# Two raw-weight buffers ahead of the attention, and the order of work at the key stage, the first transposes and the last tile

### What is the reference?

```python
def _L0_attn_ref(x, ...):        # linear attention over a memory M, 8 of 32 heads are distinct
    sig_q = elu(x @ Wq.T + bq) + 1
    out = (sig_q @ M) / (sig_q . z + EPS)      # per head
    return repeat(out, 4) @ Wo.T
def _L0_xattn_ref(latents, context, Wq, Wk, Wv, Wo):   # 16 batches, 64 latents + 64 context rows
    h = concatenate([context, latents], axis=1)
    q = latents @ Wq             # 512 -> 32 heads x 128
    k, v = h @ Wk, h @ Wv        # 4 key heads, 8 query heads for each
    out = softmax(q k^T / sqrt(128)) v
    return out @ Wo
def _L0_ffn_ref(h, router_weight, router_bias, expert_bias):
    scores = softmax(h @ router_weight.T + router_bias)      # 64 experts
    w = the 8 largest of scores, the rest zero
    return h * w.sum() + w @ expert_bias
x = x + _L0_attn_ref(layernorm(x), ...)
x = x + _L0_xattn_ref(layernorm(x), ctx, ...)
x = x + _L0_ffn_ref(layernorm(x), ...)        # x is (16, 64, 512) float32
```

### Which lines change?

Query pairs 3 and 5 get their raw weights in the space of `probs`, which the attention uses later; the other pairs keep `wq_raw`, and each load waits for the last reader of its own buffer. The last vlat tile is written to bank 0 in place of bank 3. The order of the splits and sums on ScalarE and VectorE is another in the pairs ahead of the attention: `summed_high` and `summed_low` are divided in an outer and an inner part. In the first stage two of the three filler transposes before the second context tile go, and tiles 2 and 3 are transposed three matmuls earlier. In the last tile the copies of the transposed rows come ahead of a scaling of rows, the negated maximum is taken by one reduction, and twelve filler transposes stand before the last transpose of weights.

```diff
@@ banks
+            if (kind, i) == ("vlat", NT - 1):
+                return bank[0]
@@ raw weights
+        def early_odd(p):
+            return isinstance(p, int) and p in range(KPAIRS + 1, LEAD, 2)
         def raw_weights(p):
+            if early_odd(p):
+                return probs[:, :, :, :].rearrange("p b (k j) n -> p (b k) (j n)", j=2)
             return k_raw if isinstance(p, int) and p == 1 else wq_raw[:, :, :]
@@ SyncE
+            load_pair(KPAIRS)
             for p in range(LEAD):
-                load_pair(p + 2)
+                if p != 1:
+                    load_pair(max(p + 2, KPAIRS + 1))
@@ TensorE
-            spin(3)
+            spin(1)
...
-                if (t, c) == (0, 3):
+                if (t, c) == (1, 2):
                     context_transposes(1)
-                early = t == 0 and c < 2
+                early = c < 2
...
             def product_4(p):
-                pe.wait_ge(q_summed, 7 * p[0] + 2)
+                pe.wait_ge(q_summed, 7 * p[0] + 2 if follows(p[0], 1) else 1)
             def product_5(p):
+                if not follows(p[0], 1):
+                    pe.wait_ge(q_summed, 2)
...
                 if p == 0:
-                    pe.wait_ge(mm_act, mm_act_count(mm("vlat", 7)))
                     pe.wait_ge(sig_lo, 2 * NT)
...
             expert_mix(NT - 2)
+            spin(12)
             expert_weights(NT - 1)
@@ ScalarE
                 if t == 6:
-                    summed_high(1, 1)
+                    outer_high(1, 1)
+            act.wait_ge(mm_done, mm("vlat", NT - 1) + 1)
             t_high(1)
+            t_high(2)
+            save_latent_values(NT - 1)
             for p in range(LEAD + 1):
-                if p == 0:
-                    t_high(2)
                 copy_1(p)
                 if p == 0:
                     t_high(3)
+                    inner_high(1, 1)
...
-                if p < LEAD:
+                if p < LEAD - 1:
                     direct_high(p + 2, p % 2)
+                elif p == LEAD:
+                    direct_high(p + 1, (p + 1) % 2)
...
+            save_last_xn()
             scale_rows(NT - 2)
-            save_last_xn()
@@ VectorE
-            summed_low(1, 1)
+            outer_low(1, 1)
             t_low(1)
+            t_low(2)
             for p in range(LEAD + 1):
-                if p:
+                if 0 < p < LEAD:
                     direct_low(p + 1, (p + 1) % 2)
+                if p == 0:
+                    sum_11(p)
                 sum_u2(p)
-                if p == 0:
-                    t_low(2)
-                if p < LEAD:
-                    sum_11(p)
+                if p == LEAD:
+                    direct_low(p + 1, (p + 1) % 2)
                 if p == 0:
                     t_low(3)
+                elif p < LEAD:
+                    sum_11(p)
                 if p < LEAD:
                     if p:
-                        summed_low(p + 1, (p + 1) % 2)
+                        outer_low(p + 1, (p + 1) % 2)
                     sum_u3(p)
                     sum_21(p)
+                    inner_low(p + 1, (p + 1) % 2)
                     sum_22(p)
...
+                if e == NT - 1:
+                    nc.vector.tensor_reduce(top[:, r, 1, 0:1], logits, axis=AX, op=ALU.max, negate=True)\
+                        .then_inc(e_max_ready, 1)
+                    settled(nc.vector.max(top[:, r, 0, :], logits))
```

More of the change, by code:

```diff
@@ L272, in decoder_layer @@
         wq_loaded = sem("wq_loaded")
+        wq_early = sem("wq_early")
         wo_loaded = sem("wo_loaded")
@@ L489, in load_pair @@
             def load_pair(p):
-                sp.wait_ge(form_lo, 4 * p if follows(p, 3) else 4)
-                sp.dma_start(wq_raw[:, :, :], wq_rows[:, :, bass.ds((p - KPAIRS) * (2 * P), 2 * P)])\
-                  .then_inc(wq_loaded, 16)
+                rows = wq_rows[:, :, bass.ds((p - KPAIRS) * (2 * P), 2 * P)]
+                if follows(p, LEAD + 1):
+                    sp.wait_ge(form_lo, 4 * p)
+                elif p <= KPAIRS + 1:
+                    sp.wait_ge(form_lo, 4)
+                else:
+                    sp.wait_ge(form_lo, 4 * (p - 1))
+                if early_odd(p):
+                    sp.dma_start(raw_weights(p), rows).then_inc(wq_early, 16)
+                else:
+                    sp.dma_start(raw_weights(p), rows).then_inc(wq_loaded, 16)
             def store_keys(p):
@@ L901, in _ @@
                 pe.wait_ge(tr_used, tr("latent", t) + 1)
+                if t == NT - 1:
+                    pe.wait_ge(tr_used, tr("latent", NT - 2) + 1)
                 values(mm("vlat", t), wkv2, xn_cols, t)
@@ L1081, in step @@
                 if first_step:
+                    pe.wait_ge(mm_act, mm_act_count(mm("vlat", NT - 1)))
                     pe.wait_ge(tr_used, tr("latent", NT - 1) + 1)
@@ L1189, in direct_high @@
             def direct_high(p, slot):
+                if early_odd(p):
+                    act.wait_ge(wq_early, 16 * ((p - KPAIRS + 1) // 2))
+                elif follows(p, LEAD):
+                    act.wait_ge(wq_loaded, 16 * (p - 2))
+                elif follows(p, 2):
+                    act.wait_ge(wq_loaded, 16 * (p // 2 + 1))
                 if follows(p, 2):
-                    act.wait_ge(wq_loaded, 16 * p)
                     act.wait_ge(q_done, 7 * p - 7)
@@ L1203, in scale_keys, with outer_high @@
                 act.wait_ge(k_scaled, p + 1)
-            def summed_high(p, slot):
+            def outer_high(p, slot):
                 act.wait_ge(form_summed, 4 * p + 1)
@@ L1209, in summed_high, with inner_high @@
                 high(form_dst(slot, 0, S1), raw_pair(p, 1)).then_inc(form_hi, 1)
+            def inner_high(p, slot):
                 act.wait_ge(form_summed, 4 * p + 4)
                 high(form_dst(slot, 0, S2), raw_pair(p, 0)).then_inc(form_hi, 1)
+            def summed_high(p, slot):
+                outer_high(p, slot)
+                inner_high(p, slot)
             def copy_1(p):
@@ L1378, in t_high @@
                 high(t_block((T2, 3, T4, T1)[r], 0), sums[:, (1, 2, 3, 0)[r], :, :]).then_inc(t_hi, 1)
-            for t in range(NT):
+            for t in range(NT - 1):
                 save_latent_values(t)
@@ L1765, in direct_low, with outer_low @@
                 low(form_dst(slot, 1, A11), raw_weights(p)[:, :, 0:P], form_dst(slot, 0, A11)).then_inc(form_lo, 1)
-            def summed_low(p, slot):
+            def outer_low(p, slot):
                 dve.wait_ge(form_hi, 4 * p + 2)
@@ L1771, in summed_low, with inner_low @@
                 low(form_dst(slot, 1, S1), raw_weights(p)[:, :, P:2 * P], form_dst(slot, 0, S1)).then_inc(form_lo, 1)
+            def inner_low(p, slot):
                 dve.wait_ge(form_hi, 4 * p + 4)
                 low(form_dst(slot, 1, S2), raw_weights(p)[:, :, 0:P], form_dst(slot, 0, S2)).then_inc(form_lo, 1)
+            def summed_low(p, slot):
+                outer_low(p, slot)
+                inner_low(p, slot)
             def sum_into(dst, left, k_bank):
@@ L1794, in sum_11 @@
                 if not follows(p, 1):
+                    dve.wait_ge(q_copied, 1)
                     dve.wait_ge(t_lo, 2)
@@ L1803, in sum_u3 @@
                 dve.wait_ge(q_done, 7 * p + 4)
-                dve.wait_ge(q_summed, 7 * p + 1)
+                dve.wait_ge(q_summed, 7 * p + 2)
                 sum_into(u3[:, :], u2[:, :], bank[2][:, :])
@@ L1926, in expert_max @@
                                                            in1=rout_b, op0=ALU.mult, op1=ALU.add))
-                settled(nc.vector.max(top[:, r, 0, :], logits))
-                nc.vector.tensor_scalar(top[:, r, 1, 0:1], top[:, r, 0, 0:1], -1.0, None, ALU.mult)\
-                    .then_inc(e_max_ready, 1)
+                if e == NT - 1:
+                    nc.vector.tensor_reduce(top[:, r, 1, 0:1], logits, axis=AX, op=ALU.max, negate=True)\
+                        .then_inc(e_max_ready, 1)
+                    settled(nc.vector.max(top[:, r, 0, :], logits))
+                else:
+                    settled(nc.vector.max(top[:, r, 0, :], logits))
+                    nc.vector.tensor_scalar(top[:, r, 1, 0:1], top[:, r, 0, 0:1], -1.0, None, ALU.mult)\
+                        .then_inc(e_max_ready, 1)
                 nc.vector.match_replace(rest, top[:, r, 0, :], logits, TAKEN).then_inc(e_rest_ready, 1)
```

### Where does the old version spend its time?

The page is one execution under the profiler, slowest core; times in us unless marked ns, Lnnn a source line. Parts: engine busy times, 40 slices in busy tenths (PEclk is TensorE's granted clock), DMA queues, the critical chain, the costliest instruction groups (busy, mean ns, idle before and its releaser), DMA issues.

```text
span 697.5 us, 11041 instructions
## 1 busy us (share of the span) xinstructions
PE 687.2 (99%) x3560; PEld 579.3 (83%) x3560; DVE 520.5 (75%) x1098; ACT 351.1 (50%) x1047; POOL 133.8 (19%) x136
## 2 busy tenths in 40 slices
PE   8999999999999999999999999999999999999996
PEld 7888888888878788888888888888888888788884
DVE  3774966778877888677678876767877657878887
ACT  4454845455443454454346643555635435755543
POOL 0296000000512232022020220210202000322321
PEclk9999999999999999999999999999999999999998
DMA  9996240001325557433342733423643414231101
GB/s 329 371 351 245 67 145 1 1 0 46 121 76 193 184 160 251 142 122 106 107 152 68 233 105 105 150 84 103 191 143 113 141 41 129 77 115 61 46 32 60
DMA packets 70605, 90.14 MB, mean 129 GB/s; under 512 B 4192, under 2 KB 48480, under 8 KB 70560
## 3 DMA queue, kind: packets, MB, share of 16 engines
q1 hardware_dynamic: 65632, 81.71, 35.7%
q10 hardware_dynamic: 4928, 7.87, 3.1%
HBM read 62.29 MB, written 27.26 MB: 128 GB/s over the span
## 4 chain that ended last, share of the span: by engine, by line
PE 93%; DVE 3%; ACT 2%; POOL 1%; issue 1%; ACTq 0%; DVEq 0%; POOLq 0%
PE bank L978 24%; PE bank L907 23%; PE bank L727 13%; PE bank L1091 8%; PE bank L881 6%; PE bank L1147 6%; PE bank L1121 4%; PE bank L718 2%; PE bank L1047 1%; PE bank L846 1%; PE bank L768 1%; PE bank L812 1%; DVE forms L1566 1%; PE bank L802 1%; PE bank L750 0%
## 5 line engine op out<-in xcount | busy, mean ns | idle before, releaser
L978 PE MATMUL bank<-regA,oT 128*128 128x512 f32 x762 | 180.2, 391 | 0.2 <-DVE oT L1566 0.2
L978 PEld LDWEIGHTS bank<-regA,oT 128*128 128x128 f32 x762 | 142.0, 188 | 29.6 <-DVE oT L1566 0.4
L1474 ACT ACTIVATE probs<-bank,negmax 128x128 f32<-128x128 f32 x256 | 89.9, 377 | 42.8 <-DVE negmax L2007 42.8
L907 PE MATMUL bank<-xnT,forms 128*128 128x512 f32 x432 | 108.8, 396 | 0.5 <-DVE qbuf L1776 0.4
L907 PEld LDWEIGHTS bank<-xnT,forms 128*128 128x128 f32 x432 | 79.0, 188 | 17.6 <-DVE qbuf L1776 1.9
L907 PE MATMUL bank<-regC,forms 128*128 128x512 f32 x324 | 83.8, 397 | 1.6 <-DVE qbuf L1776 0.9
L1181 ACT CAST oT<-bank 128x512 fp32r<-128x512 f32 (+1 forms) x66 | 37.7, 573 | 79.5 <-PE bank L1147 76.5
L907 PEld LDWEIGHTS bank<-regC,forms 128*128 128x128 f32 x324 | 59.0, 188 | 13.4 <-DVE regC L1566 1.3
L1181 ACT CAST pT<-bank 128x512 fp32r<-128x512 f32 x64 | 34.6, 593 | 66.9 <-PE bank L1121 66.7
L727 PE MATMUL bank<-regC,xnT 128*128 128x512 f32 x256 | 68.0, 396 | 0.0
L648 POOL TENSOR_TENSOR diff<-wq_raw 128x256 f32<-128x256 f32 x17 | 13.4, 786 | 283.3 <-DVE forms L1566 283.3
(11 more groups left out here) (195 smaller groups left out, 1058.8 us busy)
## 6 DMA issues: line engine op xcount, KB each, us to landing
q_dram<-qbuf SPq DMA_DIRECT2D x32, 512.0 KB, 3.2
qbuf<-q_dram SPq DMA_DIRECT2D x31, 512.0 KB, 4.8
raw<-in_L_xattn_Wo SPq DMA_DIRECT2D x4, 2048.0 KB, 10.5
wq_raw<-in_L_xattn_Wq SPq DMA_DIRECT2D x16, 512.0 KB, 4.1
raw<-in_L_attn_Wo SPq DMA_DIRECT2D x6, 1024.0 KB, 8.9
k_ring<-keys_dram SPq DMA_DIRECT2D x32, 128.0 KB, 3.5
v_raw<-vals_dram SPq DMA_DIRECT2D x64, 64.0 KB, 3.4
resid<-in_x SPq DMA_DIRECT2D x4, 512.0 KB, 11.6
```

The lines of the kernel that those rows point to most:

```text
L907: last = nc.tensor.matmul(k_bank[:, :], forms[:, p[1], a, i, c, :], right(b)[:, c, :], start=j == 0, stop=j == 5)
L978: last = nc.tensor.matmul(bank[7][:, :], oT[:, a, h, :], wo[:, b, h, :], start=h == 0 and i == 0, stop=h == GH - 1 and i == 2)
L1474: last = nc.scalar.activation(probs[:, bb, p, :], bank[bb][:, p * P:(p + 1) * P], ACT.Exp, bias=negmax[:, bb, p:p + 1], accum_out=rowsum[: ...
```

### What were the times without the change?

| what | value |
|---|---|
| time, median of 3 runs | 699.2 us (698.98 to 699.37) |
| profiled execution | 699.29 us, its span 697.5 us |
| TensorE matmuls busy | 687.2 us (99%) |
| VectorE busy | 520.5 us (75%) |
| ScalarE busy | 351.1 us (50%) |
| GpSimd busy | 133.8 us (19%) |
| TensorE busy, 0 to 20 us | 18.25 us of 20.00 |
| TensorE busy, 180 to 200 us | 18.44 us of 20.00 |
| TensorE busy, 220 to 240 us | 19.59 us of 20.00 |
| TensorE busy, 680 to 698 us | 11.75 us of 18.00, granted clock 0.84 |

### Did it help?

About level: a run takes 0.49% less time than it did.

The changed kernel takes 695.83 us (median of 6 runs, 695.70 to 696.11), the kernel before 699.29 us (median of 6 runs in the same session, 698.98 to 699.51). The ratio is 0.9951, 95% interval 0.9938 to 0.9964: 3.5 us faster. The profiled execution's span is 694.3 us, where that of before was 697.5 us.

The account below looks back on a forecast made before the run. TensorE, busy 99% of the span, was taken to bound the kernel, so only its holes could be won. The terms 1.8 + 0.3 + 0.3 + 0.9 = 3.3 us gave 695.9 us, 8 times in 10 within 694.7 to 697.9 us.

Parts of the forecast that it names:

- Pair 0: First query pair on TensorE: 2.07 us lost between first and fifth product in time; new bank and earlier splits win 1.8 us.
- the wait of 0.2 us that it expected for product 5: Pair 0: by the durations of the splits, product 7 is ready in time and product 5 waits some 0.2 us.
- The cause of the first hole: Pair 0: holes come from the copy emptying the last vlat tile's bank and the third block's late low part; 2.07 us lost.
- Nothing is won by the second weight buffer itself: Query pairs: ScalarE's waits for weights lie beside a dense TensorE, so the second buffer alone wins nothing.
- Pairs 1 to 5: Later pairs: lighter VectorE order closes most of the 0.41 us idle between 220 and 240 us, winning 0.3 us.
- The start: First stage: two of three fillers go, at most 0.57 us; with earlier transposes 0.3 us is taken.
- The last tile: Copies start some 0.35 us earlier, single reduction spares about 0.15 us, fillers give about 0.4 us: 0.9 us.
- the fillers would keep the clock up: Last tile: fillers keep TensorE's clock up, giving about 0.4 us in the last transpose and the following mix.
- The way to a slower end: GpSimd's sums lengthen VectorE's, 0.7 us in each of six pairs; low-clock fillers overrun by 1 us: 701.1 us; slower, chance 0.04.

### Why was the prediction right, and where its steps failed?

The forecast was 695.9 us and the measured time is 695.83 us, so the sum was right. Its steps were so in part. The main mechanism was the forecast one, but that the sum is met to 0.1 us is luck: in the traces two terms were low by 0.4 us each and two high by 0.3 us each.

**Pair 0, the main cause.** The forecast took 1.8 us from closing the holes of the first pair of weights, by splitting the two late blocks of the latents on ScalarE ahead of the copy that empties the last value tile's bank, and giving that tile another bank. The mechanism was right and the size low by 0.4 us. From pair 0's first product to pair 1's sixth, which is the second in the order of work, the time fell from 13.22 to 11.00 us, and with the changed kernel's pair 0 put back alone the time rose from 695.83 to 698.24 us, 2.4 us of the whole 3.5 us. Two holes closed: one of 0.82 us ahead of the second product in pair 0's order of work (product 6), which waited for the copy, and 1.4 us between there and the fifth (product 4), which waited for VectorE's first sum, and that stood behind a late low part. The forecast compared with twelve matmuls that took 2.81 us; unhindered ones take 2.72 us. And the wait of 0.2 us that it expected for product 5 came to at most 0.07 us (twelve matmuls from 196.62 to 199.41, 2.79 us).

**The cause of the first hole was named only by half.** The forecast blamed the copy that empties the bank and counted the new bank among the cures. With the tile back in bank 3 and its copy merely put first on ScalarE, the kernel took 695.79 us, so beside the new order the bank was not needed. Whether the new bank would have closed the hole with the old order was not tried. The copy was late because it stands behind a split for the next pair in ScalarE's program: ScalarE idled 1.08 us for the sum of weights that this split takes from GpSimd, and the copy began 1.55 us after the first product.

**"Nothing is won by the second weight buffer itself."** This step failed where it was used, in the new order. With one buffer and all else as changed the kernel took 699.96 us, 4.1 us more. The forecast read that ScalarE's waits for weights cost nothing in the kernel before, which its trace bears out, and carried that over to the new order. But the new order releases the buffer later: the load left 4.37 us ahead of the next pair's sixth product before (213.56 less 209.19), and 2.56 us ahead of it in the kernel with one buffer (211.17 less 208.61). The first split then came 1.72 us after that product had begun (212.89 less 211.17), where before it was 0.71 us ahead (212.85 against 213.56), and the copy of the first product stood behind it. Order and buffer win together. From the sixth product of pair 1 to that of pair 6 the kernel before takes 49.07 us, the changed one with VectorE's order of before 48.96 us, so the second buffer wins next to nothing beside that order; with the new order it is 51.70 us with one buffer and 47.60 us with two.

**Pairs 1 to 5.** The forecast took 0.3 us, for the 0.41 us of idle time that a 20 us slice showed. The trace shows 1.47 us won: pairs that now follow each other every 9.52 us had stood 10.23, 9.77 and 9.97 us apart in the last three of the five, part of that behind the slice that the forecast had read, and with holes of 0.1 to 0.3 us inside time that is called busy. With VectorE's old order put back alone the kernel took 696.99 us, 1.16 us more, and the 0.41 us of idling ahead of a pair's product 3 came back.

**A part was given back in the first attention step.** The forecast did not see this. From the last pair's sixth product to the second step's scores 12.47 us became 13.28 us. The timeline of the changed kernel there:

```profile
247.37 0.38 SPq L508 DMA_DIRECT2D wq_raw<-in_L_xattn_Wq  x1
...
251.14 1.95 PE L1113 MATMUL bank<-k_ring,qbuf 128*128 128x128 f32 x16
...
251.74 0.62 ACT L1204 CAST forms<-wq_raw 128x512 fp32r<-128x512 f32 x1 [1.17 <-DMA wq_raw<-in_L_xattn_Wq]
...
253.06 1.28 DVE L2061 TENSOR_REDUCE negmax<-bank 128x4 f32<-128x512 f32 x2
```

and the lines of the kernel before that stand against them:

```profile
248.76 0.38 SPq L491 DMA_DIRECT2D wq_raw<-in_L_xattn_Wq  x1
...
254.44 1.95 PE L1091 MATMUL bank<-k_ring,qbuf 128*128 128x128 f32 x16
...
255.53 0.69 DVE L2007 TENSOR_REDUCE negmax<-bank 128x4 f32<-128x512 f32 x1
```

In both kernels pair 7 is loaded when pair 6 has left the buffer. With the new order that is 3.77 us ahead of the scores (251.14 less 247.37), before 5.68 us (254.44 less 248.76). The split waits for the landing until 251.74, VectorE's low part comes after it, and the maximum of the scores only then. It begins 1.92 us after the scores (253.06 less 251.14), before 1.09 us after them (255.53 less 254.44). The 0.83 us between them agree with the 0.81 us given back.

No run changed this alone, but all eight traces bear it out: the maximum begins between 1.09 and 2.15 us after the scores, the stretch takes between 12.47 and 13.51 us, and the one less the other is 11.35 to 11.38 us in every trace. It is the order that costs and not the second buffer: with one buffer the stretch takes 13.33 us. With VectorE's old order in the pairs and both buffers the load leaves 5.65 us ahead and the maximum begins 1.47 us after the scores. There the low part waits for no load but stands behind a sum, where the kernel before had it ahead of that sum. By this reading 0.38 us of the 0.83 (1.47 less 1.09) come from that place in VectorE's order, and the rest from the later landing. Of the 1.47 us won in the pairs there remain 0.66 us.

**The start.** The forecast took 0.3 us from two fillers fewer and earlier transposes. It won nothing that can be seen: with the old start the first pair began at 190.81 us, in six traces with the new one at 190.81 us in the mean. The traces of one start spread by 0.65 us, so the +0.39 us of the changed kernel's own trace lies within what changes from run to run. In it ScalarE waited 1.25 us for the second half of the first weights, before 0.45 us; what moves that landing, and what else moves the start, stays open.

**The last tile.** The forecast took 0.9 us, the traces show 0.62 us. The earlier copies brought the logits 0.27 us forward and the single maximum 0.19 us more. The faster transpose and the mix ran 0.14 and 0.49 us shorter, but only 0.21 us of that reached the end, since the last addition now waits for ScalarE's scaling; and 0.06 us went to VectorE's longer way from the maximum to the weights. That makes 0.61 us. The step that failed is that the fillers would keep the clock up: without them the kernel took 695.85 us, and the granted clock stayed 1.00 where it had been 0.50. So the clock was higher for another reason; the shorter idling ahead of the transpose, 1.50 us in place of 1.85, is the likely one and was not tried alone.

**The way to a slower end** was that GpSimd's sums of weights would lengthen VectorE's, and that the fillers would run at the low clock and delay the transpose. Neither came about: VectorE's sums took 0.68 to 0.69 us before and after in these pairs, and the twelve fillers ran in 1.47 us at the full clock.

So 2.2 + 0.7 + 0.0 + 0.6 us in the traces stand against the forecast's 1.8 + 0.3 + 0.3 + 0.9 us, for pair 0, the later pairs less what the attention gave back, the start and the last tile. The times of single parts add up less well: 2.4 us for pair 0 and 1.2 us for VectorE's order, with the 0.6 us that the traces show in the last tile, are 4.2 us against 3.5 us measured. Runs of one kernel differ by 0.4 us and more, which can hide most of that; the rest stays open.

### What carries over to other kernels?

When TensorE waits for a bank, look at what the engine that empties it did just before: here it stood in program order at work for the next pair, and moving that work was enough (695.79 us with the old bank, 695.83 us with a new one). A wait that costs nothing is free only in the order in which it was measured; before a buffer is called useless or a release is moved later, measure from the release to the landing against the next use. A gain can be given back where the next stage waits for a load that the new order releases later: here 0.81 of 1.47 us.

### What did the runs show of the hardware?

- The granted clock of a thin stretch differed between two kernels that idled almost alike ahead of it. After 1.85 us of idling before one small transpose it was granted 0.50 of full speed in the mix that followed, and after 1.50 us 1.00, in one trace of each. The mix took 1.23 and 0.74 us. The Trainium skill, in "TensorE: Matmul & The Clock Gate", section "Part 1: The HAM clock gate", says that this clock gate has two states, 1.2 and 2.4 GHz; the two stretches, at 0.50 and 1.00, agree.
- Dense split float32 matmuls of 512 columns start 0.227 us apart here (2.72 us for twelve), with a weight load for each. The same page of the Trainium skill, section "Wait — 56ns, not 53.3ns?", has 0.2157 us for matmuls back to back at the full clock; for this kernel the measured distance decides.
- VectorE and GpSimd both took longer while both worked in SBUF. A subtraction of 128x1024 on VectorE took 1.76 us while GpSimd summed weights (at 189.82 us in the changed kernel) and 1.21 us afterwards (at 192.98 us), and GpSimd's sum of 128x256 took 1.60 us then and 0.74 us beside VectorE's sums out of the banks (at 204.05 us). The Trainium skill, in "SBUF — State Buffer", section "Terms", says that the two engines share a pair of ports that one holds for a whole instruction. Here both became longer, which fits waiting for one another in turn; no run here took it apart.
